# Running sums of the early shift and scale columns, held in a PSUM bank instead of SBUF (adaLN block with attention, 8 cores)

## The chip, the cores and the metric

The kernel runs on the 8 cores of one Trainium2 chip. The cores don't exchange data: each computes its own rows of the output. The metric is device time in microseconds (us) of the slowest core. The engines are TensorE (PE in the profile, its weight loads PEld), VectorE (DVE), ScalarE (ACT), GpSimd (POOL) and SyncE (SP), which issues the DMAs.

## The reference, cut to what matters

```python
mod = (_silu(L0_c) @ L0_wmod).reshape(L0_c.shape[0], 6, 1, -1)
sa, ca, ga, sb, cb, gb = (mod[:, 0], mod[:, 1], mod[:, 2], mod[:, 3], mod[:, 4], mod[:, 5])
...
h = _layernorm(x, axis=-1) * (1 + ca) + sa
x = x + ga * _L0_attn_ref(h, Wq, Wk, Wv, Wo, bo)      # causal attention, 16 heads of 64
h = _layernorm(x, axis=-1) * (1 + cb) + sb
x = x + gb * _L0_ffn_ref(h, W, b, lora_A, lora_B, gate_w, gate_b)
```

x is 4 x 1024 x 1024 in float32, c is 4 x 1024 and wmod is 1024 x 6144. What the change touches is the first line, for sa and ca alone: for each of 1024 features a shift and a scale, the product of silu(c) with two blocks of wmod. The first projection of the attention needs them, since its input is h.

## The kernel before

Each core takes one batch row and half of its query tiles. The weights and activations are split in a high and a low part, and a projection is three products (hi by hi, lo by hi, hi by lo) that add up in PSUM.

**The early sums.** sa and ca are computed in three groups of features, `MOD_GROUPS = ((0, 1, 2, 3), (4, 5), (6, 7))`, in tiles of 128. For a group, `early_piece` (L1110 to L1126) adds up eight terms on VectorE, one for each tile of 128 inputs: a piece of wmod (`early_w`, eight buffers in SBUF) times silu(c) (one value for each partition) plus the running sum. Group 0 has 1024 columns and its sum is in `mod_acc`. Groups 1 and 2 have 512 columns each; their sums are in the two halves of `late_w[:, 0, :]`, an SBUF buffer that isn't used for anything else yet. The first term of a group is a `tensor_scalar` (L1121), the other seven are `scalar_tensor_tensor` (L1124), each waiting on the semaphore `early_sum` for the one before.

**From the sums to the projection.** `early_columns(group)` on TensorE (L636) waits for the sum and adds it up over the partitions, with 8 or 16 matmuls of one column each against ones, into the bank psPV (L643). ScalarE's `mod_columns(group)` (L906) copies these to `mod_cols`. Then, for each of 16 steps (`FIRST_STEPS`: 0 to 3 own tokens with features 0 to 3, 4 to 7 the other tokens with the same features, 8 and 9 own tokens with features 4 and 5, 10 and 11 the other tokens, 12 to 15 likewise with features 6 and 7), ScalarE applies shift and scale (L941, into `Pb`) and makes the high part (L945, `hT_hi`), GpSimd subtracts to get the low part (L505, `hT_lo`, from two SBUF operands), and TensorE runs the matmuls of the step (L684): the products with the high part first, then those with the low part. Of step 15 the low part is VectorE's (L1141).

**The order around the change** is written out by hand, and each engine works its list from first to last. VectorE: statistics and normalization of its own rows, group 0, three weight splits, the same for the other rows, then groups 1 and 2 back to back, then L1141. TensorE: in a step k of 3 to 7, 10 and 11 the transposes of the other rows stand between the high and the low products (`TRANSPOSES_BEHIND`), and `COLUMNS_BEHIND = {6: 1, 10: 2}` puts `early_columns(1)` behind step 6 and `early_columns(2)` behind step 10. ScalarE calls `mod_columns(1)` ahead of step 8 and `mod_columns(2)` ahead of step 12. After step 15 TensorE starts the rest of the projection (L600), and then come eight pairs of heads.

**The banks.** The first projection accumulates in psX, both halves of psB, the second half of psA and psT1. The first half of psA (`psS[0][:, 0:HALF]`) is written by the warm-up matmuls ahead of `early_columns(0)` and next by the scores of the first pair of heads.

Of the kernel before, what the change touches and what calls it, by code (L numbers as in the profile page):

```python
# [21 lines left out]
ALU = mybir.AluOpType  # L22
# [8 lines left out]
KT = E // P  # L31
# [5 lines left out]
HALF = 512  # L37
# [179 lines left out]
def attention_phase(nc, x, c, wearly, wlate, wqkv, wo, w, lb, bo, other_limit, mod_cols, identf, ones, ctxT, Wo, wo_at,  # L217
# [5 lines left out]
    with ExitStack() as ctx:  # L223
        def sb(name, shape, dt=F32):
            return ctx.enter_context(nc.sbuf_tensor(name, shape, dt))

        def sem(name):
            return ctx.enter_context(nc.semaphore(name))
# [46 lines left out]
        early_acc = (acc[:, :], late_w[:, 0, 0:HALF], late_w[:, 0, HALF:E])  # L275
# [7 lines left out]
        c_in, c_exp, c_silu = sb("c_in", [P, KT]), sb("c_exp", [P, KT]), sb("c_silu", [P, KT])  # L283
# [4 lines left out]
        def psum(name, shape):  # L288
# [3 lines left out]
        psS = [psA, psB]  # L292
# [15 lines left out]
        early_sum, early_cols, mod_ready, first_v_loaded = (  # L308
            sem("early_sum"), sem("early_cols"), sem("mod_ready"), sem("first_v_loaded"))
# [678 lines left out]
        def _(dve):  # L988
# [121 lines left out]
            def early_piece(i):  # L1110

                group = 0 if i < 8 else 1 if i < 12 else 2
                columns = 2 * P * len(MOD_GROUPS[group])
                rows = E // columns
                first = (i - GROUP_PIECES[group][0]) * rows
                dve.wait_ge(early_loaded[i % EARLY_RING], 16 * (i // EARLY_RING + 1))
                for r in range(rows):
                    a, k = early_acc[group], first + r
                    w = early_w[i % EARLY_RING][:, r * columns:(r + 1) * columns]
                    if k == 0:  # L1120
                        ins = dve.tensor_scalar(a, w, c_silu[:, k:k + 1], None, ALU.mult)  # L1121
                    else:
                        dve.wait_ge(early_sum, KT * group + k)
                        ins = dve.scalar_tensor_tensor(out=a, in0=w, scalar=c_silu[:, k:k + 1], in1=a, op0=ALU.mult,  # L1124
                                                       op1=ALU.add)
                    ins.then_inc(early_sum, 1)  # L1126

# [2 lines left out]
            for i in GROUP_PIECES[0]:  # L1130
                early_piece(i)
# [4 lines left out]
            for group in (1, 2):  # L1136
                for i in GROUP_PIECES[group]:
                    early_piece(i)
# [654 lines left out]
```

## Time and profile before

| | us |
|---|---|
| median of 3 runs | 569.27 (568.96 to 569.47) |
| the profiled execution's own time | 569.05 |
| its span, first to last instruction, slowest core (core 1) | 566.2 |
| spans of all eight cores | 562.2 to 566.2 |
| TensorE busy | 501.2 (89%) |
| VectorE busy | 411.0 (73%) |
| ScalarE busy | 272.9 (48%) |
| GpSimd busy | 126.7 (22%) |

The span ends where the last instruction of core 1 ends; 2.85 us of the execution's own time lie around it. A row of the timeline gives the start and the duration of an instruction, and in brackets how long its engine sat idle before it and who released it. A duration runs from when the instruction is at the head of its engine to its end, so an instruction that is held up by another engine shows as a long one and not as idle time.

### The profile page before, as it was taken

To read this page: it belongs to the slowest core of one execution; us is meant where nothing else is said; L and a number is where in the kernel's file an instruction comes from. 1 tells how busy PE (TensorE), PEld (TensorE's weight loads), DVE (VectorE), ACT (ScalarE), POOL (GpSimd) and SP (SyncE) were. 2 spreads that over 40 slices of the span, in tenths; PEclk is the share of its full clock that TensorE was granted. 3 is DMA by queue.
4 is the path that set the end of the run, shared out by engine and by line. 5 is a ranking of instruction groups with operands and counts; after the bars stand their busy time and mean duration, and the time that the engine had idled before them with its cause. 6 is when DMAs were issued, how large, how long until landed. Compare 5 with 4: busy or idle time off the path is not lost. (4 is left out here: it accounts for less than half of the span.)

```text
span 566.2 us, 7404 instructions; the slowest of 8 cores (562.2 to 566.2 us)
## 1 busy us (share of the span) xinstructions
PE 501.2 (89%) x2680; PEld 421.7 (74%) x2680; DVE 411.0 (73%) x719; ACT 272.9 (48%) x507; POOL 126.7 (22%) x65
## 2 busy tenths in 40 slices
PE   0577889999999999999999999999868999489995
PEld 0465667888887878887887888888746888389995
DVE  4999547756865985885787696586979839966654
ACT  1556655655564644664464556354294335213220
POOL 1034631111200301111111030110059506221110
PEclk9979897999999999999999999999977999979999
DMA  7995054602724352363171273118682009000011
GB/s 203 334 341 199 1 159 107 164 19 74 164 60 75 97 126 76 67 157 59 27 181 35 74 193 106 40 35 248 198 234 47 0 2 278 1 0 39 1 42 69
DMA packets 16291, 61.33 MB, mean 108 GB/s; under 512 B 2304, under 2 KB 2688, under 8 KB 15232
## 3 DMA queue, kind: packets, MB, share of 16 engines
q1 hardware_dynamic: 16256, 60.87, 39.0%
q8 instruction: 21, 0.34, 0.2%
q14 instruction: 14, 0.11, 0.1%
HBM read 54.57 MB, written 2.10 MB: 100 GB/s over the span
## 5 line engine op out<-in xcount | busy, mean ns | idle before, releaser
L600 PE MATMUL psX<-hT_hi,W_hi 128*128 128x512 f32 x280 | 114.9, 410 | 0.0
L600 PE MATMUL psX<-hT_lo,W_hi 128*128 128x512 f32 x280 | 110.6, 395 | 0.0
L600 PE MATMUL psX<-hT_hi,W_lo 128*128 128x512 f32 x280 | 110.6, 395 | 0.0
L499 POOL TENSOR_TENSOR W_lo<-W_in,W_hi 128x1024 fp32r<-128x1024 f32 x21 | 50.1, 2386 | 252.7 <-ACT W_hi L895 252.7
L821 ACT ACTIVATE PT_hi<-psT 128x512 fp32r<-128x512 f32 (+1 forms) x96 | 47.1, 525 | 61.4 <-PE psT L565 61.1
L600 PEld LDWEIGHTS psX<-hT_hi,W_lo 128*128 128x128 f32 x280 | 53.0, 189 | 11.5
L600 PEld LDWEIGHTS psX<-hT_lo,W_hi 128*128 128x128 f32 x280 | 53.3, 190 | 9.1
L600 PEld LDWEIGHTS psX<-hT_hi,W_hi 128*128 128x128 f32 x280 | 53.4, 191 | 9.0
L1010 DVE TENSOR_SCALAR Pb<-Pb,rinv 128x256 f32<-128x256 f32 (+1 forms) x64 | 58.2, 909 | 0.3
L1018 DVE TENSOR_TENSOR PT_lo<-psT,PT_hi 128x512 fp32r<-128x512 f32 (+1 forms) x96 | 54.2, 591 | 4.2 <-ACT PT_hi L821 4.0
L565 PE MATMUL psT<-identf,Pb 128*128 128x128 f32 x320 | 48.2, 281 | 6.9 <-DVE Pb L1010 4.3
L584 PE MATMUL psPV<-PT_hi,Vs 128*128 128x256 f32 x192 | 47.8, 286 | 1.7 <-DVE PT_lo L1018 1.7
L845 ACT ACTIVATE Zs<-psX 128x512 f32<-128x512 f32 x34 | 20.4, 599 | 56.9 <-PE psX L600 56.9
L1000 DVE TENSOR_REDUCE negmax<-psB 128x1 f32<-128x512 f32 (+1 forms) x32 | 30.4, 950 | 23.3 <-PE psB L550 23.2
L565 PEld LDWEIGHTS psT<-identf,Pb 128*128 128x128 f32 x320 | 37.1, 143 | 13.4 <-DVE Pb L1010 9.3
L585 PE MATMUL psPV<-PT_lo,Vs 128*128 128x256 f32 x192 | 45.2, 283 | 0.0
L1000 DVE TENSOR_REDUCE negmax<-psA 128x1 f32<-128x256 f32 (+1 forms) x32 | 22.1, 690 | 31.8 <-PE psA L550 31.3
L584 PEld LDWEIGHTS psPV<-PT_hi,Vs 128*128 128x128 f32 x192 | 37.1, 193 | 3.6 <-DVE PT_lo L1018 3.3
L1062 DVE SCALAR_TENSOR_TENSOR mod_acc<-late_w,c_silu,mod_acc 128x1024 f32<-128x1024 f32 x28 | 38.8, 1385 | 0.1
L585 PEld LDWEIGHTS psPV<-PT_lo,Vs 128*128 128x128 f32 x192 | 37.2, 194 | 0.0
L809 ACT ACTIVATE Pb<-psB,negmax 128x512 f32<-128x512 f32 (+1 forms) x32 | 29.0, 905 | 14.8 <-DVE negmax L1000 14.8
L809 ACT ACTIVATE Pb<-psA,negmax 128x256 f32<-128x256 f32 (+1 forms) x32 | 22.1, 691 | 24.9 <-DVE negmax L1000 24.9
(268 smaller groups left out, 1047.6 us busy)
## 6 DMA issues: line engine op xcount, KB each, us to landing
late_w<-in_wlate SPq DMA_DIRECT2D x32, 512.0 KB, 6.6
W_in<-in_wqkv SPq DMA_DIRECT2D x23, 512.0 KB, 5.2
early_w<-in_wearly SPq DMA_DIRECT2D x16, 512.0 KB, 18.7
Ww_in<-in_w SPq DMA_DIRECT2D x4, 1160.0 KB, 10.6
xn<-in_x SPq DMA_DIRECT2D x8, 512.0 KB, 14.1
Qx<-Qs SPq DMA_DIRECT2D x16, 256.0 KB, 3.7
Wo_in<-in_wo SPq DMA_DIRECT2D x4, 1024.0 KB, 11.0
xt<-in_x SPq DMA_DIRECT2D x4, 512.0 KB, 10.7
```

Source lines behind the costliest of these rows:

```text
L499: pool.tensor_tensor(out=W[1][:, part, :, :], in0=W_in[:, n % 2, :, :], in1=W[0][:, part, :, :].bitcast(F32), op=ALU.subtract).then_inc(w_ ...
L565: last = pe.transpose(psT[i % 2][:, t * P:(t + 1) * P], Pb[:, u % 2, (k0 + t) * P:(k0 + t + 1) * P], identf[:, :])
L584: pe.matmul(psPV[:, q], v, hi[:, k, q], start=k == 0, stop=False)
L585: last = pe.matmul(psPV[:, q], v, lo[:, k, q], start=False, stop=k == tiles - 1)
L600: last = pe.matmul(out, weight, moving, start=i == 0, stop=i == ZMM - 1)
L809: act.activation(Pb[:, u % 2, 0:width], psS[u % 2][:, 0:width], ACT.Exp, bias=negmax[:, u:u + 1], accum_out=rowsum[:, u:u + 1]).then_inc(e ...
L821: act.activation(hi[:, k0:k0 + nk, q:q + P], psT[i % 2][:, 0:nk * P].rearrange("p (k q) -> p k q", q=P), ACT.Copy).then_inc(pthi_done, 1)
L845: act.activation(z_copy(pair, unit)[:, :], psZ[:, :] if pair else first_bank[unit], ACT.Copy).then_inc(zs_done, 1)
L1000: dve.tensor_reduce(negmax[:, u:u + 1], psS[u % 2][:, 0:key_tiles(u) * P], AX.X, ALU.max, negate=True).then_inc(max_done, 1)
L1010: dve.tensor_scalar(Pb[:, u % 2, 0:width], Pb[:, u % 2, 0:width], rinv[:, u:u + 1], None, ALU.mult).then_inc(norm_done, 1)
L1018: dve.tensor_tensor(lo[:, k0:k0 + nk, q:q + P], psT[i % 2][:, 0:nk * P].rearrange("p (k q) -> p k q", q=P), hi[:, k0:k0 + nk, q:q + P].bit ...
L1062: ins = dve.scalar_tensor_tensor(out=acc[:, :], in0=late_w[:, i % 2, :], scalar=c_silu[:, k:k + 1], in1=acc[:, :], op0=ALU.mult, op1=ALU.add)
```

## The change

The running sum of groups 1 and 2 stands in the first half of psA for terms 0 to 6. Term 7, the last, reads it there and writes the sum to where it was before, in `late_w[:, 0, :]`, so that TensorE reads the same place. Group 0 stays as it was. Both groups use the same bank, one after the other. Two waits are added on the first term of a group: group 1 waits for `early_cols` 1, that is for the columns of group 0 on TensorE and with them the warm-up matmuls, and group 2 waits for the last term of group 1. The number and the order of instructions on every engine stay the same.

```diff
                 for r in range(rows):
-                    a, k = early_acc[group], first + r
+                    k = first + r
+                    running = psS[0][:, 0:HALF] if group else early_acc[group]
+                    a = early_acc[group] if k == KT - 1 else running
                     w = early_w[i % EARLY_RING][:, r * columns:(r + 1) * columns]
                     if k == 0:
+                        if group == 1:
+                            dve.wait_ge(early_cols, 1)
+                        elif group:
+                            dve.wait_ge(early_sum, KT * group)
                         ins = dve.tensor_scalar(a, w, c_silu[:, k:k + 1], None, ALU.mult)
                     else:
                         dve.wait_ge(early_sum, KT * group + k)
-                        ins = dve.scalar_tensor_tensor(out=a, in0=w, scalar=c_silu[:, k:k + 1], in1=a, op0=ALU.mult,
+                        ins = dve.scalar_tensor_tensor(out=a, in0=w, scalar=c_silu[:, k:k + 1], in1=running, op0=ALU.mult,
                                                        op1=ALU.add)
                     ins.then_inc(early_sum, 1)
```

## Rows read from the trace of the kernel before

**Rows 1.** the page: span, busy time and share of each engine.

```profile
span 566.2 us, 7404 instructions; the slowest of 8 cores (562.2 to 566.2 us)
...
PE 501.2 (89%) x2680; PEld 421.7 (74%) x2680; DVE 411.0 (73%) x719; ACT 272.9 (48%) x507; POOL 126.7 (22%) x65
```

**Rows 2.** waits, 28 to 80 us: who waited for whom, total, times, longest.

```profile
ACT mod_cols L910 <- PE psPV L643: 7.0, 2, 4.9
```

**Rows 3.** timeline, TensorE: start, us, engine, line, instruction, count, idle before.

```profile
49.96 0.50 PE L684 MATMUL psB<-hT_lo,W_hi 128*128 128x512 f32 x1 [0.61 <-POOL hT_lo L505]
...
53.33 0.50 PE L684 MATMUL psB<-hT_lo,W_hi 128*128 128x512 f32 x1 [0.29 <-POOL hT_lo L505]
...
53.88 1.05 PE L643 MATMUL psPV<-ones,late_w 128*128 128x1 f32 x8
...
56.86 0.50 PE L684 MATMUL psX<-hT_hi,W_hi 128*128 128x512 f32 x1 [0.68 <-ACT hT_hi L945]
...
61.91 0.48 PE L684 MATMUL psB<-hT_lo,W_hi 128*128 128x512 f32 x1
...
64.65 1.05 PE L643 MATMUL psPV<-ones,late_w 128*128 128x1 f32 x8 [2.26 <-DVE late_w L1124]
...
67.62 0.79 PE L684 MATMUL psX<-hT_hi,W_hi 128*128 128x512 f32 x1 [0.20 <-ACT hT_hi L945]
...
74.18 0.39 PE L600 MATMUL psT<-hT_hi,W_hi 128*128 128x512 f32 x1
```

**Rows 4.** timeline, VectorE, the same stretch.

```profile
45.00 0.48 DVE L1121 TENSOR_SCALAR late_w<-early_w,c_silu 128x512 f32<-128x512 f32 x1
...
46.38 0.75 DVE L1124 SCALAR_TENSOR_TENSOR late_w<-early_w,c_silu,late_w 128x512 f32<-128x512 f32 x1
...
47.17 0.75 DVE L1124 SCALAR_TENSOR_TENSOR late_w<-early_w,c_silu,late_w 128x512 f32<-128x512 f32 x1
...
50.56 1.58 DVE L1124 SCALAR_TENSOR_TENSOR late_w<-early_w,c_silu,late_w 128x512 f32<-128x512 f32 x1
...
52.17 1.66 DVE L1124 SCALAR_TENSOR_TENSOR late_w<-early_w,c_silu,late_w 128x512 f32<-128x512 f32 x1
...
71.64 0.69 DVE L1141 TENSOR_TENSOR hT_lo<-Pb,hT_hi 128x512 fp32r<-128x512 f32 x1 [7.04 <-ACT hT_hi L945]
```

**Rows 5.** timeline, GpSimd, the same stretch.

```profile
48.21 1.70 POOL L505 TENSOR_TENSOR hT_lo<-Pb,hT_hi 128x512 fp32r<-128x512 f32 x1 [8.09 <-ACT hT_hi L945]
...
49.87 1.72 POOL L505 TENSOR_TENSOR hT_lo<-Pb,hT_hi 128x512 fp32r<-128x512 f32 x1
...
56.88 1.29 POOL L505 TENSOR_TENSOR hT_lo<-Pb,hT_hi 128x512 fp32r<-128x512 f32 x1 [1.93 <-ACT hT_hi L945]
```

**Rows 6.** timeline, around 420 us, GpSimd and VectorE.

```profile
419.53 2.67 POOL L512 TENSOR_TENSOR Wo_lo<-Wo_in,Wo_hi 128x1024 fp32r<-128x1024 f32 x1
...
420.14 0.69 DVE L1018 TENSOR_TENSOR PT_lo<-psT,PT_hi 128x512 fp32r<-128x512 f32 x1
```

**Rows 7.** groups by form, VectorE: mean ns after the bar.

```profile
L1018 DVE TENSOR_TENSOR PT_lo<-psT,PT_hi 128x512 fp32r<-128x512 f32 x64 | 42.2, 680 | 4.2 <-ACT PT_hi L821 4.0
```

**Rows 8.** timeline, ScalarE, the same stretch.

```profile
48.83 0.63 ACT L945 ACTIVATE hT_hi<-Pb 128x512 fp32r<-128x512 f32 x1
...
50.19 0.63 ACT L945 ACTIVATE hT_hi<-Pb 128x512 fp32r<-128x512 f32 x1
```

**Rows 9.** windows: stretch, length, busy of PE, PEld, DVE, ACT, POOL; PEclk; DMA; GB/s.

```profile
45.00:53.75 8.75, 6.14 (x32) 4.26 (x32) 8.29 (x9) 6.38 (x9) 5.54 (x4) 1.00 0.62 222
...
53.75:65.00 11.25, 8.26 (x44) 6.47 (x44) 10.39 (x9) 5.71 (x10) 7.49 (x5) 1.00 0.00 1
...
66.00:69.50 3.50, 3.30 (x12) 2.32 (x10) 0.00 (x0) 3.40 (x6) 1.76 (x2) 0.54 0.00 0
```

**Rows 10.** timeline, VectorE after the first projection.

```profile
83.18 0.75 DVE L1060 TENSOR_SCALAR mod_acc<-late_w,c_silu 128x1024 f32<-128x1024 f32 x1 [3.00 <-DMA late_w<-in_wlate]
```

**Rows 11.** waits of the DMA queue, 60 to 90 us.

```profile
SPq L414 <- DVE Qs L1036: 38.0, 1, 38.0
```

## The prediction, made blind

> **What bounds the kernel now.** I read the page first: TensorE is busy for 89% of a span of 566.2 us [rows 1]. So what counts is where TensorE idles or runs slowly, and whether the change reaches such a place. The sums in question run at 45 to 65 us, so the next view was who waited for whom there. ScalarE waited twice for the columns on TensorE, 7.0 us in total and 4.9 us the second time [rows 2]. The timeline of TensorE says why: the columns of group 2 start at 64.65, after 2.26 us idle that VectorE's sum ended [rows 3]. The columns of group 1 start at 53.88 without such a wait; just ahead of them stands a product that waited for GpSimd (53.33, idle 0.29), and one more of that kind is shown at 49.96 (idle 0.61).
>
> The timeline of VectorE has the core of the matter. The same instruction on the same shape, 128x512, takes 0.75 us at 46.38 and 47.17 and 1.58 and 1.66 at 50.56 and 52.17 [rows 4]. GpSimd's low parts do the same: 1.29 us at 56.88, but 1.70 and 1.72 at 48.21 and 49.87 [rows 5]. Set side by side, they take turns: GpSimd runs from 49.87 to 51.59, and VectorE's row that starts at 50.56 ends at 52.14, that is 0.55 after GpSimd let go. Both read two SBUF operands. Where VectorE reads one operand from PSUM, the row at 420.14 takes 0.69 us wholly inside a GpSimd instruction of 419.53 to 422.20 [rows 6], and over 64 such the mean is 680 ns [rows 7]. So it is the pair of SBUF operands that is held, and the change takes one of the two away in 14 of 16 instructions (in the two that start a group the operand was one, and its output moves). The Trainium skill says the same as a mechanism (SBUF — State Buffer, SBUF: two separate sides): a port pair shared by VectorE and GpSimd is taken by one for a whole instruction, and VectorE takes it with two SBUF inputs. By that rule the trace agrees: one side waits in full, no row shows a mere slowing.
>
> **The change, part by part.**
>
> *VectorE.* No row shows a read and a write of PSUM in one VectorE instruction. The bounds: from below 0.68 us [rows 7], from above 1.5, twice the 0.75 of the SBUF form, if reading and writing one bank took turns. I take 0.75, since the nearest rows with and without a PSUM operand are 0.68 and 0.69 (71.64 in rows 4). The step from one to the next is 0.79 (46.38 to 47.17), and I take 0.80. The first term takes 0.48 now and I give it 0.70. Group 1 starts at 45.00 and ends at 45.00 + 0.75 + 7 x 0.80 = 51.35 instead of 52.17 + 1.66 = 53.83. Group 2 ends at 51.35 + 6.4 = 57.75 instead of just ahead of 64.65. The two added waits cost nothing: the columns of group 0 are long done at 45, and the last term of group 1 is waited for as each term is anyway.
>
> A page of the Trainium skill speaks against this (VectorE: DVE Perf Modes, the TRN2 errata): a fixed part of 120 cycles from PSUM against 58 from SBUF, at 0.96 GHz an estimate of 0.065 us more for each of 14, so 0.9 us. The pair 0.68 and 0.69 shows none of it, and the slack below is wider than that.
>
> *GpSimd and the columns of group 1.* Its instruction on step 4 starts at 48.21 and, no longer held, takes 1.29: it ends at 49.50. The high part of step 5 ends at 48.83 + 0.63 = 49.46, that of step 6 at 50.19 + 0.63 = 50.82 [rows 8]. So GpSimd does step 5 from 49.50 to 50.79 and step 6 from 50.87 to 52.16. TensorE, 0.04 behind, starts its product of step 6 at 52.20 instead of 53.33: 1.13 us earlier, and the columns behind it at 52.75 instead of 53.88. The sum, ready at 51.35, leaves 1.4 us of slack.
>
> *From there to the columns of group 2.* The columns release ScalarE, this the high part of step 8, this TensorE at 56.86 (idle 0.68, ended by ScalarE). The chain has nothing else in it, so this becomes 55.73. From 56.86 to the last product of step 10 at 61.91 TensorE has no idle time, so that one starts at 60.78, and the columns may start 0.34 after it: at 61.12 instead of 64.65. That is 3.53 us, of which 1.13 is GpSimd's and 2.40 the wait for the sum. What is late next is TensorE's own work: the sum, ready at 57.75, has 3.4 us of slack, or 0.21 for each of the 16 terms.
>
> *The clock.* In 66.00 to 69.50 the granted clock was 0.54 of full speed, so near the 1.2 GHz level, against 1.00 in 53.75 to 65.00 [rows 9]. What came before it was the idle time of 2.26 us and then one-column matmuls. The 24 matmuls from 67.62 to the start of L600 at 74.18 took 6.56 us; at full clock they take 24 x 0.23 = 5.5 (18 of them stand between 56.86 and 61.10, in 4.24 us). The idle time goes, and the pattern that is left (columns, a step, 0.6 idle) is like that around 53.88 to 56.86, where the clock stayed at 1.00. I count 1.04 us saved. It isn't hidden by ScalarE: the last low part stands at 71.64 + 0.69 = 72.33, or 7.7 after the columns start, and TensorE would come to its last product at 2.97 + 5.5 = 8.5 after it.
>
> *The rest.* From L600 on nothing hangs on a fixed time. VectorE's wait of 3.00 us at 83.18 is for a DMA [rows 10], which stands in the queue behind a wait for VectorE's split of Q [rows 11], and this comes from the same projection: it moves along. DMA moved 222 GB/s in 45.00 to 53.75, 1.9 MB, and nothing after [rows 9]; that is the two last weights (1.05 MB) and under two pieces of wmod, so the last piece is there before 49 and the faster VectorE, which wants the fifth one at 51.35, doesn't run dry.
>
> The sum is 3.53 + 1.04 = 4.57, from the profiled execution's own 569.05 gives 564.5. The median is 0.22 above that execution, so 564.5 to 564.7; I say 564.6.
>
> **The rivals.**
>
> *The clock falls all the same*, there or a few us later. For it: ahead of 66.00 stand also one-column matmuls of 1.05 us, and these stay. Against: the same columns at 53.88 had no such effect. 569.05 - 3.53 = 565.5.
>
> *GpSimd isn't relieved*, since what held it is something else. Then the columns of group 1 stay at 53.88 and those of group 2 come at 61.91 + 0.34 = 62.25: 2.40 + 1.04 gained, 565.6. Against: the 1.29 at 56.88, which fell in a gap of VectorE's holding.
>
> *Slower: a VectorE instruction that reads and writes the same PSUM bank costs more.* The place is the chain of 16 terms that begins at 45.00. Up to a step of 0.97 (columns of group 1 at 52.75) it costs nothing, above it eats the gain, and the time is beyond that of before when 45.00 + 16 x p is later than 64.6, so from p = 1.23. With the upper bound of 1.5 the sum of group 2 ends at 69.0, 4.4 late: 573.5. For it: no row shows the form. Against: reads alone cost nothing, and no row has a PSUM operand that costs half as much again.
>
> *It doesn't do what it says*: one SBUF operand is enough to be held. Then VectorE and GpSimd alternate as now, and the time is 569. Against it stands the row at 420.14, where GpSimd was in the midst of an instruction and VectorE read one SBUF operand.
>
> *More than forecast*: the granted clock is uneven later too, and a core with a lower clock there now gets another pattern. Spans differ by 4 us between cores, so 1 to 2 us more could come: 562.9.
>
> **How the numbers follow.** The forecast 0.60 (563.6 to 565.2 on its own), clock 0.13, GpSimd 0.07, more 0.07, no effect 0.04, PSUM dearer 0.09 (of it 0.05 above a step of 1.23, the rest between). The range reaches down to the case of more, 562.8, and up past the clock and GpSimd cases and part of the dearer ones, 566.8. A difference of 0.2%, 1.1 us, is about what can be told from no change. Faster by over that: 0.60 + 0.13 + 0.07 + 0.07 and 0.03 of the dearer ones = 0.90; within: 0.04 + 0.01 = 0.05; slower: 0.05.
>
> **What would show it.** In the profile after: VectorE's 128x512 terms all near 0.75, none near 1.6, and the last of them done near 58; GpSimd's low parts near 1.3 throughout; columns of group 1 near 52.8 and of group 2 near 61.1 with no idle time before them ended by VectorE; ScalarE's second wait for the columns down from 4.9 to about 2.5; granted clock near 1.00 in the 5 us behind the columns; L600 near 69.6. The forecast is wrong if the terms take over 0.97, if GpSimd keeps its 1.7, or if the clock drops once more, in this order of weight. If all of it holds and the time is still above 566, the gain was given back after L600.

## The result, and the profile after

The changed kernel takes 563.42 us (median of 4 runs, 562.77 to 564.04) against 569.12 (568.07 to 569.47) of the kernel before on the same chip. The ratio is 0.9898 with a 95% interval of 0.9876 to 0.9919, so 4.6 to 7.1 us less. A second series on another chip gave 562.62 us (561.65 to 563.21) and 0.9912 (0.9896 to 0.9928), about 5.0 us less. Forecast was 564.6 with a range of 562.8 to 566.8. In some executions the cores of one die or both run at a lower clock and take some per cent longer; the ratios leave these out and the medians don't, so two runs are compared by their ratios.

The slowest core of the profiled execution after is core 3 (the two instructions more than before are the added waits on VectorE), and its first lines on the page answer to [rows 1]:

```profile
span 561.0 us, 7406 instructions; the slowest of 8 cores (555.6 to 561.0 us)
...
PE 499.1 (89%) x2680; PEld 420.5 (75%) x2680; DVE 405.1 (72%) x719; ACT 272.9 (49%) x507; POOL 124.0 (22%) x65
```

The cores reach the stage at different times (the first term of group 1 starts between 42.8 and 45.9 us), so from here on times are given from that start, called t0: 45.00 on core 1 before, 45.69 on core 3 after. VectorE's timeline after, answering to [rows 4] (merged rows, so the duration covers the count):

```profile
45.69 0.75 DVE L1128 TENSOR_SCALAR psA<-early_w,c_silu 128x512 f32<-128x512 f32 x1
46.48 4.92 DVE L1131 SCALAR_TENSOR_TENSOR psA<-early_w,c_silu,psA 128x512 f32<-128x512 f32 x6
51.44 0.75 DVE L1131 SCALAR_TENSOR_TENSOR late_w<-early_w,c_silu,psA 128x512 f32<-128x512 f32 x1
52.29 0.76 DVE L1128 TENSOR_SCALAR psA<-early_w,c_silu 128x512 f32<-128x512 f32 x1
53.08 4.91 DVE L1131 SCALAR_TENSOR_TENSOR psA<-early_w,c_silu,psA 128x512 f32<-128x512 f32 x6
58.03 0.75 DVE L1131 SCALAR_TENSOR_TENSOR late_w<-early_w,c_silu,psA 128x512 f32<-128x512 f32 x1
68.40 0.69 DVE L1148 TENSOR_TENSOR hT_lo<-Pb,hT_hi 128x512 fp32r<-128x512 f32 x1 [9.62 <-ACT hT_hi L945]
```

No term is held any more: six of them fit in 4.92 us, 0.82 each with their gaps. The sums are complete at t0 + 6.50 and t0 + 13.09. GpSimd, answering to [rows 5], takes 1.33 for each instruction with its gap:

```profile
48.90 3.98 POOL L505 TENSOR_TENSOR hT_lo<-Pb,hT_hi 128x512 fp32r<-128x512 f32 x3 [8.08 <-ACT hT_hi L945]
53.20 1.27 POOL L505 TENSOR_TENSOR hT_lo<-Pb,hT_hi 128x512 fp32r<-128x512 f32 x1 [0.32 <-ACT hT_hi L945]
56.17 5.32 POOL L505 TENSOR_TENSOR hT_lo<-Pb,hT_hi 128x512 fp32r<-128x512 f32 x4 [1.70 <-ACT hT_hi L945]
```

TensorE, answering to [rows 3]:

```profile
50.24 0.50 PE L684 MATMUL psB<-hT_lo,W_hi 128*128 128x512 f32 x1 [0.20 <-POOL hT_lo L505]
...
52.93 0.50 PE L684 MATMUL psB<-hT_lo,W_hi 128*128 128x512 f32 x1
53.27 0.95 PE L643 MATMUL psPV<-ones,late_w 128*128 128x1 f32 x8
...
56.14 0.50 PE L684 MATMUL psX<-hT_hi,W_hi 128*128 128x512 f32 x1 [0.68 <-ACT hT_hi L945]
...
61.19 0.49 PE L684 MATMUL psB<-hT_lo,W_hi 128*128 128x512 f32 x1
61.51 0.95 PE L643 MATMUL psPV<-ones,late_w 128*128 128x1 f32 x8
...
64.38 0.50 PE L684 MATMUL psX<-hT_hi,W_hi 128*128 128x512 f32 x1 [0.68 <-ACT hT_hi L945]
...
70.00 0.39 PE L600 MATMUL psT<-hT_hi,W_hi 128*128 128x512 f32 x1
```

The columns of group 2 (61.51) have no idle time ahead of them, and stand right behind the last product of step 10. What remains are two waits of 0.68 for ScalarE, ahead of steps 8 and 12. In the list of waits ScalarE's own for the columns went from 7.0 us (longest 4.9) [rows 2] to this:

```profile
ACT mod_cols L910 <- PE psPV L643: 4.2, 3, 2.4
```

The granted clock stayed at full speed from the columns of group 1 to L600 (stretch, length, TensorE busy, clock, DMA), where it was 0.54 behind the columns of group 2 before [rows 9]:

```profile
54.00:61.00 7.00, 6.32 (x31) 1.00 0.01 1
61.00:66.00 5.00, 4.32 (x27) 1.00 0.00 0
66.00:70.00 4.00, 4.00 (x19) 1.00 0.00 0
```

The same marks on all eight cores of both profiled executions:

| from t0 in us, lowest to highest of eight cores | before | after |
|---|---|---|
| columns of group 1 start | 8.88 to 8.89 | 7.58 to 7.60 |
| columns of group 2 start | 19.65 to 19.67 | 15.80 to 15.88 |
| L600 starts | 29.04 to 30.46, mean 29.65 | 24.29 to 24.35, mean 24.32 |
| of it, columns of group 2 to L600 | 9.38 to 10.81, mean 10.00 | 8.46 to 8.52, mean 8.48 |

So the stage is 5.33 us shorter in the mean over the cores: 1.30 up to the columns of group 1, 2.53 from there to those of group 2, 1.51 behind them.

### The profile page after: what moved, and what is told of

The parts are those of the page before. It is cut to its first block and busy times, and to the rows that moved or that the text cites. A ratio compares the mean times of both kernels' runs of the same rounds, so it can differ in the third digit from the quotient of the medians.

```text
span 561.0 us, 7406 instructions; the slowest of 8 cores (555.6 to 561.0 us)
## 1 busy us (share of the span) xinstructions
PE 499.1 (89%) x2680; PEld 420.5 (75%) x2680; DVE 405.1 (72%) x719; ACT 272.9 (49%) x507; POOL 124.0 (22%) x65
## 5 line engine op out<-in xcount | busy, mean ns | idle before, releaser
L600 PE MATMUL psX<-hT_hi,W_hi 128*128 128x512 f32 x280 | 114.9, 410 | 0.0
L600 PE MATMUL psX<-hT_lo,W_hi 128*128 128x512 f32 x280 | 110.4, 394 | 0.0
L600 PE MATMUL psX<-hT_hi,W_lo 128*128 128x512 f32 x280 | 110.3, 394 | 0.0
L600 PEld LDWEIGHTS psX<-hT_hi,W_lo 128*128 128x128 f32 x280 | 53.0, 189 | 11.4
L600 PEld LDWEIGHTS psX<-hT_lo,W_hi 128*128 128x128 f32 x280 | 53.3, 190 | 9.0
L600 PEld LDWEIGHTS psX<-hT_hi,W_hi 128*128 128x128 f32 x280 | 53.2, 190 | 8.9
```

The costliest lines, as they stand in the source:

```text
L600: last = pe.matmul(out, weight, moving, start=i == 0, stop=i == ZMM - 1)
```

## The experiments

All are judged first by these local marks, which repeat within a few hundredths where the clock doesn't differ, and then by the time.

**Which operand counts: read_psum and write_psum.** Both take the PSUM bank for one side of the instruction only, and neither carries the running sum on, so what they compute isn't the layer. In read_psum each later term reads the bank and writes SBUF:

```diff
-                    a = early_acc[group] if k == KT - 1 else running
+                    a = running if k == 0 else early_acc[group]
```

> The first term of groups 1 and 2 goes to PSUM, and each later term reads it there and writes to the SBUF place, so the running sum isn't carried on (the sums are wrong, the instructions' shapes are as in the change). One SBUF and one PSUM input, SBUF output. Theory (what is held is the pair of SBUF inputs): all 14 terms near 0.75 as in the change, time as the change, 563.4 within 1. Rival (the output's place counts, an SBUF write is held too): terms near 1.6 and the time of before, 569.

In write_psum each later term reads SBUF and writes the bank:

```diff
-                    a = early_acc[group] if k == KT - 1 else running
+                    a = early_acc[group] if k in (0, KT - 1) else running
...
-... scalar=c_silu[:, k:k + 1], in1=running, op0=ALU.mult,
+... scalar=c_silu[:, k:k + 1], in1=early_acc[group], op0=ALU.mult,
```

> The counterpart: each later term of groups 1 and 2 reads the SBUF place and writes PSUM, the last one writes SBUF (the running sum isn't carried on). Two SBUF inputs, PSUM output. Theory (inputs): the terms that fall beside GpSimd's instructions near 1.6, the others 0.75, time as before, 569 within 1. Rival (output): all near 0.75, 563.4.

Measured: read_psum 563.78 us, ratio 0.9902 (0.9871 to 0.9933); write_psum 568.62 us, ratio 0.9995 (0.9977 to 1.0013). The groups of VectorE by form on core 1, between 43 and 66 us (after the bar busy time and mean ns of one), first read_psum:

```profile
L1131 DVE SCALAR_TENSOR_TENSOR late_w<-early_w,c_silu,psA 128x512 f32<-128x512 f32 x14 | 10.5, 747 | 0.9
```

then write_psum:

```profile
L1131 DVE SCALAR_TENSOR_TENSOR psA<-early_w,c_silu,late_w 128x512 f32<-128x512 f32 x12 | 14.4, 1200 | 0.8
```

For this two-input instruction the reading side decides. With two SBUF inputs the mean is 1200 ns writing PSUM and 1199 writing SBUF (the kernel before, same core and form); with one it is 747 writing SBUF and 755 writing PSUM (the change, core 3). L600 came at t0 + 24.3 in read_psum and at 28.9 to 31.1 in write_psum.

**The other side of the holding: pool_small.** The kernel before, with all VectorE operands in SBUF, and GpSimd's instructions cut to 16 of 512 columns. The rest of the low part isn't computed, and TensorE reads the high part in its place:

```diff
-                pool.tensor_tensor(out=h_half(1, i), in0=affine[:, i % 4, :], in1=h_half(0, i).bitcast(F32),
-                                   op=ALU.subtract).then_inc(lnlo_done, 1)
+                w = HALF if i < 4 else 16
+                pool.tensor_tensor(out=h_half(1, i)[:, 0:w], in0=affine[:, i % 4, 0:w],
+                                   in1=h_half(0, i)[:, 0:w].bitcast(F32), op=ALU.subtract).then_inc(lnlo_done, 1)
...
-                return W[a][:, which, k, :], hT[b][half][:, k, :]
+                return W[a][:, which, k, :], hT[0][half][:, k, :]
```

> The kernel before, with GpSimd's low parts of steps 4 to 14 cut to 16 of 512 columns, and every product with the low part of h made with its high part instead (same matmuls, other values). Theory (GpSimd's instructions are the other side of the holding): VectorE's terms all 0.75 though both inputs are in SBUF, both sums ready as in the change, the columns of group 1 as early or earlier than in the change (7.0 to 7.6 after the first term), time 563 to 564. Rival (VectorE's terms are slow for another reason, as DMA writes or TensorE's and ScalarE's reads of SBUF): terms of 1.6 remain, time 568 to 569.

Measured: 562.82 us, ratio 0.9899 (0.9876 to 0.9921). VectorE's groups by form on core 1:

```profile
L1125 DVE SCALAR_TENSOR_TENSOR late_w<-early_w,c_silu,late_w 128x512 f32<-128x512 f32 x14 | 10.5, 751 | 0.9
```

The same instruction on the same SBUF operands as before, and every term 0.75. DMA, TensorE and ScalarE went on as they did. So GpSimd's instructions were what made terms last 1.6 us. The columns of group 1 start at t0 + 7.12 and L600 at t0 + 23.8. That is only 0.5 us ahead of the change, and the shorter GpSimd instructions have a part in it, since low parts come sooner; so in this stretch the change left 0.5 us at most of what the holding cost.

**One group at a time: g1_only and g2_only.**

```diff
-                    running = psS[0][:, 0:HALF] if group else early_acc[group]
+                    running = psS[0][:, 0:HALF] if group == 1 else early_acc[group]
```

and with `group == 2` in the other.

> Only group 1 stands in PSUM; group 2's sum stays in SBUF but starts 2.4 us earlier. Theory of holding: GpSimd is free in steps 4 to 6, columns of group 1 come 7.6 us after its first term (8.9 before); group 2 now runs partly in the gap in which GpSimd has nothing to do (53.8 to 55.7), four of its terms near 1.6, and its sum ends near 60.7 by the clock of before, just ahead of TensorE's arrival at 61.1: nearly all of the gain, 4 to 4.6 us of time, group 1's first term to L600 24.5 to 25.2. Rival (each group brings its own share, the second most): only 1.1 to 1.3 us.

> Only group 2 stands in PSUM; group 1 as before. Theory (VectorE and GpSimd hold each other off where both have two SBUF operands): group 1's terms still show rows near 1.6 us and its columns come 8.9 us after its first term as before, group 2's terms are all 0.75, its columns wait for nothing but TensorE's own work, so the 2.26 us of idle time go and the clock stays up: from group 1's first term to L600 29.2 - 2.4 - 1.0 = 25.8 us; the time 3.4 below before. Rival (the gain is a matter of both groups together, since a shared bank or the starting point counts): half of the whole gain, 2.5 to 3.

Measured: g2_only 565.85 us, ratio 0.9935 (0.9910 to 0.9961), so 3.7 us with an interval of 2.2 to 5.1; L600 at t0 + 25.7 on six cores, where 25.8 was expected. On the two others, cores 2 and 3, it came at 27.3, and there the granted clock between the columns of group 1 and those of group 2 was 0.83: it fell behind TensorE's idle time of 0.68 ahead of step 8. The columns of group 1 still start at t0 + 8.9. The theory's figure stands by the marks. The rival's 2.5 to 3 us lies inside the interval of the time, so only the marks speak against it: L600 is 3.5 us earlier in the mean of the cores, of 5.33 with both groups.

g1_only missed: 566.17 us, ratio 0.9952 (0.9933 to 0.9971), 2.7 us (1.7 to 3.8) where 4 to 4.6 was expected and the rival had 1.1 to 1.3, so neither is right. The columns of group 1 came at t0 + 7.59 as expected, but those of group 2 at t0 + 17.80 and not at 16. The timeline of VectorE on core 1 shows why:

```profile
52.13 0.88 DVE L1128 TENSOR_SCALAR late_w<-early_w,c_silu 128x512 f32<-128x512 f32 x1
53.04 1.81 DVE L1131 SCALAR_TENSOR_TENSOR late_w<-early_w,c_silu,late_w 128x512 f32<-128x512 f32 x1
54.95 0.75 DVE L1131 SCALAR_TENSOR_TENSOR late_w<-early_w,c_silu,late_w 128x512 f32<-128x512 f32 x1
55.74 0.75 DVE L1131 SCALAR_TENSOR_TENSOR late_w<-early_w,c_silu,late_w 128x512 f32<-128x512 f32 x1
56.59 1.60 DVE L1131 SCALAR_TENSOR_TENSOR late_w<-early_w,c_silu,late_w 128x512 f32<-128x512 f32 x1
...
61.63 1.64 DVE L1131 SCALAR_TENSOR_TENSOR late_w<-early_w,c_silu,late_w 128x512 f32<-128x512 f32 x1
```

GpSimd had an instruction from 53.03 on, so the second term was held, then only two terms fell in the gap, and the last four were held again: five of the seven two-input terms, not four, and the first term took 0.88 in place of 0.48. The sum ended at 63.27, t0 (45.52) + 17.75. TensorE waited 1.48 us for it, and on seven of eight cores the clock from the columns to L600 was 0.82 or 0.83. The holding is the same as before; what the forecast got wrong is how many terms fall beside GpSimd's work, and at the second term the two engines start 0.01 us apart (53.03 and 53.04). L600 came 2.4 us earlier in the mean with group 1 alone and 3.5 with group 2 alone, 5.9 together, against 5.33 for both at once: the shares nearly add.

**The clock: filler.** The kernel before, with ten matmuls that nobody uses in the idle time ahead of the columns of group 2:

```diff
                 if i in COLUMNS_BEHIND:
+                    if i == 10:
+                        warm_up(10)
                     early_columns(COLUMNS_BEHIND[i])
```

> The kernel before, with ten matmuls of 512 columns (into the free half of psA) ahead of the wait for the sum of group 2: they fill some 2.3 us of idle time and compute nothing that is used. Theory (the idle time is what made the granted clock fall behind the columns): the columns of group 2 start when they did, the clock stays near 1.00 in the 5 us behind them, from these columns to L600 8.5 us instead of 9.5 to 10.8, the time 1.0 us below before. Rival (the fall comes at that point whatever TensorE did): 9.5 and no gain, or a loss where the fillers last beyond the sum.

The first series gave 570.86 us and a ratio of 1.0012 (0.9936 to 1.0088), which says nothing either way. From the columns of group 2 to L600 it took 8.47 to 8.62 us on seven of eight cores. On core 0 it took 10.17: the clock fell to 0.62 from 66 us on, behind an idle time of only 0.68. On core 4 the clock had fallen to 0.86 ahead of the fillers, so that they outlasted the sum and the columns came 1.4 us late. A second series:

> The kernel before with ten filler matmuls ahead of the wait for group 2's sum, once more, since the first time on one chip gave no clear time. Theory (idle time makes the clock fall): columns of group 2 to L600 8.6 us on most cores (9.4 to 10.8 before), so 28.3 from group 1's first term; time 1.0 to 1.5 below before, 568. Rival (the clock's loss only moves to a later place): the stretch is shorter but the time is that of before, 569.

Measured in it: 566.48 us, ratio 0.9983 (0.9971 to 0.9995), 0.3 to 1.6 us less. On all eight cores the columns of group 2 start at t0 + 19.67 to 19.69, just as before, and from there to L600 it is 8.55 to 8.62 us instead of 9.38 to 10.81. The granted clock on core 0 of the kernel before (stretch, length, TensorE busy, clock, DMA):

```profile
60.80:63.50 2.70, 0.42 (x4) 0.97 0.00 0
63.50:65.22 1.72, 1.72 (x8) 0.50 0.00 0
65.22:70.35 5.13, 5.13 (x15) 0.52 0.00 0
```

and on core 0 with the fillers:

```profile
60.00:64.30 4.30, 4.30 (x22) 1.00 0.00 0
64.30:69.00 4.70, 4.02 (x23) 1.00 0.00 0
```

The matmuls behind the columns and their order are the same in both. So with the idle time filled the clock stayed up, and with it left open the clock fell to its lower level (0.50 of full speed, the 1.2 GHz level), which cost 1.4 us in the mean of the cores. A fall can come behind a shorter idle time too, 0.68 us on core 0 of the first series and on cores 2 and 3 of g2_only; but of sixteen cores with the fillers one fell in this place, and of eight without them all eight.

**What is late next: cols_9, cols_5_9 and cols_9_before.** With the sums early, the columns can be taken earlier on TensorE.

```diff
-COLUMNS_BEHIND = {6: 1, 10: 2}
+COLUMNS_BEHIND = {6: 1, 9: 2}
```

and `{5: 1, 9: 2}` in cols_5_9; cols_9_before is the first of the two edits made to the kernel before.

> The change, with the columns of group 2 behind step 9 instead of step 10. Its sum is there 13.1 us after the first term and TensorE ends step 9 14.7 after it, so nothing waits; ScalarE gets its shift and scale 1.1 us earlier and TensorE's idle time of 0.68 ahead of step 12 goes. Theory: TensorE is what bounds this stretch, so 0.6 to 0.7 us less than the change, 562.7. Rival: what follows waits on ScalarE's or GpSimd's parts of steps 12 to 15 instead, and nothing is gained.

> The kernel before with the columns of group 2 behind step 9 instead of step 10. The sum isn't ready there (it ends 19.6 us after the first term, TensorE would come after 16), so steps 10's matmuls stand behind the wait: theory 1.1 us of work is put behind a wait of 3.4 instead of 2.3, but ScalarE goes on as before: 0 to 1 us slower, 569 to 570. Rival: no difference since the columns start at the same time and the work behind them is covered by ScalarE's 2.9 us.

> The change itself once more, as the measure for the three beside it. Both theories: from group 1's first term to L600 24.3 us on every core, 5 to 6 us of time below before.

> The change with the columns of group 2 behind step 9. Where the first look put L600 23.35 us after group 1's first term (24.3 in the change), theory: this 0.95 reaches the end, since nothing behind L600 hangs on a fixed time: 0.9 to 1.0 below the change on the same chip. Rival: it is given back later, equal to the change within 0.3.

> The change with the columns of group 1 behind step 5 (instead of 6) and those of group 2 behind step 9. Group 1's sum ends 6.5 us after its first term, where TensorE ends step 5. Theory (TensorE's own work bounds the stretch from there on): the idle 0.68 ahead of step 8 goes as well, step 8 starts 9.6 after the first term instead of 10.5, L600 22.4 to 22.7, so 1.6 to 1.9 below the change. Rival (the columns of group 1 then wait on VectorE's last term, and ScalarE or GpSimd bounds what follows): no better than with group 2's columns moved alone, 23.3.

| kernel | columns 1, from t0 | columns 2 | L600 | us, median | ratio to before (95%) |
|---|---|---|---|---|---|
| the change (after_b) | 7.59 | 15.83 | 24.31 | 562.62 | 0.9912 (0.9896 to 0.9928) |
| cols_9_b | 7.60 | 14.72 | 23.36 | 561.59 | 0.9895 (0.9877 to 0.9912) |
| cols_5_9 | 6.55 | 13.93 | 22.58 | 561.41 | 0.9887 (0.9871 to 0.9903) |

The three ran on one chip beside the same runs of the kernel before. Locally each step is there: 0.95 less with group 2's columns moved, 1.73 with both. The 0.95 is more than the 0.6 to 0.7 expected from the idle time alone. The rows have the rest, first the change (core 0 of after_b), then cols_9_b (core 0):

```profile
62.49 0.48 PE L684 MATMUL psB<-hT_lo,W_hi 128*128 128x512 f32 x1
63.64 0.50 PE L684 MATMUL psX<-hT_hi,W_hi 128*128 128x512 f32 x1 [0.68 <-ACT hT_hi L945]
63.98 0.39 PE L684 MATMUL psX<-hT_hi,W_lo 128*128 128x512 f32 x1
```

```profile
61.92 0.48 PE L684 MATMUL psB<-hT_lo,W_hi 128*128 128x512 f32 x1
62.24 0.39 PE L684 MATMUL psX<-hT_hi,W_hi 128*128 128x512 f32 x1
62.47 0.40 PE L684 MATMUL psX<-hT_hi,W_lo 128*128 128x512 f32 x1
```

The durations of matmuls overlap, so an idle time of 0.68 puts 1.15 us between two starts that are 0.32 apart without it, which is 0.83; and the first matmul behind the wait takes 0.34 to the next start and not 0.23, which is 0.11 more.

In cols_5_9 both idle times of 0.68 are gone; ahead of the columns of group 1 there is now a small one, for the sum (core 0 of cols_5_9):

```profile
49.79 1.05 PE L643 MATMUL psPV<-ones,late_w 128*128 128x1 f32 x8 [0.17 <-DVE late_w L1131]
```

Set beside after_b directly, without cols_5_9's execution of 596.14 us in which four cores had a clock of 0.86 to 0.91, the mean of cols_9_b is 0.8 us lower (the 95% interval reaches from just below 0 to 1.7, so likely and not shown) and that of cols_5_9 is 1.2 us lower (0.4 to 2.1, so shown). The 1.6 to 1.9 us that was expected of cols_5_9 came about by the mark of L600; by the time it lies inside the interval and above the mean. cols_5_9 is the best version tried. The first series of cols_9 gave 562.08 us and 0.9919 (0.9831 to 1.0006).

cols_9_before gave 583.85 us with a ratio of 1.0231 (1.0136 to 1.0327). This says nothing of the edit: in each of its seven executions at least two cores had a clock of 0.93 or less over the whole span, where the other cores have 0.95 to 0.98, so there is none to set beside the kernel before. In the profiled one those two cores needed 500 us behind L600 instead of about 490. Locally the mean of L600 is t0 + 30.56 against 29.65, 0.9 later, but the cores lie between 28.4 and 31.6, with the clock fallen for different times on them, so a loss isn't shown either. What the marks do show is that the columns of group 2 start at t0 + 19.5 to 19.65, as before: while the sum is late, moving its columns ahead doesn't make them start sooner.

## Why the prediction was right, and what it missed

The forecast was 4.6 us, the time moved by 5.7 (4.6 to 7.1). By its steps, with the marks from t0 (after: core 3):

| step | forecast | measured |
|---|---|---|
| a term that reads and writes PSUM | 0.75 | 0.756 (mean of 12) |
| the first term of a group | 0.70 | 0.75 |
| group 1's sum ready | 6.35 | 6.50 |
| group 2's sum ready | 12.75 | 13.09 |
| product of step 6 on TensorE | 7.20 | 7.24 |
| columns of group 1 | 7.75 | 7.58 |
| from columns to columns | 8.37 | 8.24 |
| columns of group 2 | 16.12 | 15.82 |
| columns of group 2 to L600 | 8.5 | 8.49 |
| saved behind the columns of group 2 | 1.04 | 1.51, mean of the cores |

*VectorE.* The durations of the two-input terms held. The gaps between terms were 0.07 on average and not 0.05, because the term that also waits for a new piece has a longer one; the pair that the gap was read from was of the shorter kind. It cost nothing, since both sums were still 1.1 and 2.7 us ahead of their columns. But the reading that it is the pair of SBUF inputs that is held is too narrow. Group 2's first term has one SBUF input, and before it was held too, beside a GpSimd instruction (core 1), 1.49 us where the first term of group 1 took 0.48 [rows 4]:

```profile
53.24 1.71 POOL L505 TENSOR_TENSOR hT_lo<-Pb,hT_hi 128x512 fp32r<-128x512 f32 x1
...
53.75 1.49 DVE L1121 TENSOR_SCALAR late_w<-early_w,c_silu 128x512 f32<-128x512 f32 x1
```

With its output in PSUM it takes 0.76, beside a GpSimd instruction too. Of these instructions the prediction says only that their output moves, and it had no price for a held one.

*The columns of group 1: a term was left out.* The prediction took them as bound by GpSimd alone and by TensorE's order. Before, both bound them, within 0.2 us of each other. The sum was complete at 53.83, and the columns started at 53.88 [rows 3, 4], 0.55 behind the product at 53.33; after, the distance is 0.34. The list of waits of before, for 43 to 53.9 us, has the row that was overlooked, at the weight load and not at the matmul:

```profile
PEld psPV L643 <- DVE late_w L1124: 0.4, 1, 0.4
```

So the step was 1.30 us and not 1.13: 1.09 up to the product, which waited for GpSimd, and 0.21 from there to the columns, which waited for the sum. g1_only has the same 7.59, and g2_only, which leaves both, has 8.89.

*From columns to columns, and the clock.* Columns that stand right behind a matmul give way to the next one after 0.81 us, where those that had waited took 0.92 (53.27 to 54.08 after, 53.88 to 54.80 before). The prediction left this out; it is 0.1 us at either group.

*The clock term was sized on one core.* Its 1.04 is right for core 1 to the hundredth (9.53 less 8.49), and that is luck: 24 matmuls at full clock took 5.62 us and not 5.5 (its own 4.24 us for 18 give 5.65), and the 2.97 us ahead of them, taken as fixed, became 2.87. The two errors cancel. More than that, the fall was longer on cores 0, 2 and 5, where it cost 2.3 us (10.75 to 10.81 in place of 8.48), and the mean is 1.51. A range over all eight cores would have shown it beforehand. The rival in which the clock falls all the same is out: on all eight cores of both profiled executions of the change the clock was 1.00 from the columns of group 1 to L600. That the pattern which is left is always safe doesn't follow, as g2_only's cores 2 and 3 fell there.

*The rivals.* A dearer PSUM instruction is out by 0.756 against 0.75. GpSimd unrelieved is out by its 1.3 us. That one SBUF operand is enough is out by read_psum for the two-input instruction, but it is what happened to the `tensor_scalar` that writes SBUF. More than forecast through the clock of later stages is neither shown nor out, by what follows.

*The rest of the way.* The marks give 5.33 us, and in the second series the mean span of the cores with a granted clock above 0.955 fell from 563.99 (111 spans of the kernel before) to 558.34 (48 of the change), 5.65 us. What is behind L600 took 489.4 to 492.1 us on the cores before and 487.5 to 491.0 after in the first profiled execution, but 487.4 to 491.9 in the second of the same kernel. So the 0.3 us between the two figures lies within what the cores differ by, and whether anything behind L600 became faster stays open.

## What to carry to other kernels

Where one instruction form on one shape shows two durations in the timeline, lay the other engines' rows beside it: here VectorE with two SBUF inputs and GpSimd took turns, each ended late by the other's remaining time, and neither showed as idle. One instruction with a single SBUF input was held as well, so it pays to read each form by itself. An accumulator that VectorE reads each time can stand in a free PSUM bank until its last step; for the two-input instruction it is the input that must leave SBUF, and where the output goes made no difference (1200 against 1199 ns). Idle time of TensorE can have a second price behind it in the clock (0.9 to 2.3 us here behind 2.26 us of idle time), to be read on every core, and what is late next (here the place of the columns in TensorE's order) is worth another look once the first wait is gone.

## What the runs showed of the hardware that I had not expected

- Reading and writing the same PSUM bank in one VectorE instruction, 128x512, took 0.756 us against 0.751 with all operands in SBUF and nothing beside it.
- A `tensor_scalar` of 128x512 with an SBUF input is held too where it writes SBUF (1.30 in write_psum at 54.58, beside a GpSimd instruction from 53.89, and 1.49 in the kernel before at 53.75; 0.48 alone). Where it writes PSUM it takes 0.75, and isn't held: in read_psum the one at 50.45 takes 0.76 beside a GpSimd instruction from 49.80 to 51.09.
- A fall of the granted clock came behind 2.3 us of idle time on all eight cores of the kernel before, and behind 1.48 us on seven of eight in g1_only. It lasted differently on each core: from the columns of group 2 to L600 it took 9.38 to 10.81 us and 8.61 to 10.14, against 8.46 to 8.52 in the change. It also came, more rarely, behind 0.68 us: on core 0 of the first filler series and cores 2 and 3 of g2_only.
